# Four scaled-row buffers, slot-driven weight loads and unread products in a mixture-of-experts tower

**Trace summary.** The page is one execution under the profiler, slowest core; times in us unless marked ns, Lnnn a source line. Parts: engine busy times, 40 slices in busy tenths (PEclk is TensorE's granted clock), DMA queues, the critical chain, the costliest instruction groups (busy, mean ns, idle before and its releaser), DMA issues.

```text
span 307.7 us, 6586 instructions
## 1 busy us (share of the span) xinstructions
PE 270.6 (88%) x2721; PEld 207.3 (67%) x2721; DVE 197.2 (64%) x487; ACT 117.0 (38%) x193; POOL 107.6 (35%) x148
## 2 busy tenths in 40 slices
PE   6899989999898999887889899999999899899700
PEld 3888873654457653335789788888887788788600
DVE  4899539879899878997750566666655266465100
ACT  2454310235960151122104655555552454552100
POOL 9002014100000300000067438756667676634550
PEclk9599999999999999997959999999999799999965
DMA  7997000000001959300116527668787887654120
GB/s 257 317 409 300 3 0 0 2 1 0 2 0 26 373 177 335 139 0 0 38 54 176 197 63 223 209 193 254 213 268 233 258 262 250 238 117 99 14 22 7
DMA packets 18727, 44.11 MB, mean 143 GB/s; under 512 B 5001, under 2 KB 9994, under 8 KB 18698
## 3 DMA queue, kind: packets, MB, share of 16 engines
q1 hardware_dynamic: 13208, 39.97, 36.5%
q0 software_dynamic: 5120, 3.70, 7.6%
q10 hardware_dynamic: 370, 0.03, 0.1%
HBM read 40.07 MB, written 3.61 MB: 142 GB/s over the span
## 4 chain that ended last, share of the span: by engine, by line
PE 29%; DVE 21%; DMA 21%; POOL 13%; issue 8%; ACT 5%; POOLq 0%; SPq 0%; DVEq 0%; ACTq 0%
DMA out_h<-R,idx 20%; POOL out_h L449 11%; PE ps L1078 9%; DVE R L898 4%; PE ps L1129 3%; PE ps L1233 3%; PE ps L1026 3%; PE ps L1036 2%; POOL R L439 2%; DVE R L790 1%; DVE R L914 1%; ACT R L535 1%; DMA R<-in_wshift 1%; DVE bst L729 1%; PE ps L1196 1%
## 5 line engine op out<-in xcount | busy, mean ns | idle before, releaser
L449 POOL DMA_INDIRECT out_h<-R,idx x32 | 51.8, 1618 | 44.3 <-DMA out_h<-R,idx 30.4
L439 POOL DMA_INDIRECT R<-xrows,idx x32 | 38.3, 1197 | 60.6 <-DVE idx L977 51.3
L1000 DVE SCALAR_TENSOR_TENSOR xn<-ps,R 128x432 f32<-128x432 f32 x32 | 19.4, 608 | 45.9 <-ACT R L620 45.9
L1320 PE MATMUL ps<-R 128*128 128x144 f16 x576 | 44.6, 227 | 1.4 <-DVE R L993 1.4
L993 DVE SCALAR_TENSOR_TENSOR R<-ring,R 128x1536 f16<-128x1536 f32 (+1 forms) x32 | 41.9, 1352 | 3.0 <-POOL go L453 3.0
L1320 PEld LDWEIGHTS ps<-R 128*128 128x128 f16 x576 | 36.8, 98 | 4.3 <-DVE R L993 1.6
L601 ACT ACTIVATE R<-ring 128x1536 f16<-128x1536 f32 (+1 forms) x32 | 35.4, 1156 | 4.9 <-DMA ring<-in_wexp_gu 4.9
L620 ACT ACTIVATE R<-ps 128x432 f32<-128x432 f32 x32 | 17.0, 531 | 50.3 <-PE ps L1327 50.3
L1078 PE MATMUL ps<-XW,R 128*128 128x193 f32 (+1 forms) x144 | 29.3, 359 | 2.7 <-DVE XW L657 2.7
L1078 PEld LDWEIGHTS ps<-XW,R 128*128 128x128 f32 (+1 forms) x144 | 25.9, 208 | 4.6 <-DVE XW L657 3.1
L1339 PE MATMUL ps<-xn,ring 128*128 128x144 f32 x192 | 27.8, 295 | 1.3 <-issue 1.3
(11 more groups left out here) (207 smaller groups left out, 422.3 us busy)
## 6 DMA issues: line engine op xcount, KB each, us to landing
ring<-in_wexp_gu SPq DMA_DIRECT2D x16, 768.0 KB, 5.6
ring<-in_wexp_d SPq DMA_DIRECT2D x16, 576.0 KB, 4.0
ring<-in_wexp_last SPq DMA_DIRECT2D x16, 384.0 KB, 6.3
R<-in_xwin SPq DMA_DIRECT2D x7, 576.0 KB, 12.3
R<-in_wshift SPq DMA_DIRECT2D x7, 480.0 KB, 11.5
WS<-in_wshared SPq DMA_DIRECT2D x1, 864.0 KB, 17.0
xrows<-xn SPq DMA_DIRECT2D x1, 864.0 KB
out_h<-h SPq DMA_DIRECT2D x3, 288.0 KB, 2.3
```

The lines of the kernel that those rows point to most:

```text
L439: g.indirect_dma_start(xg[e][:, hh, :], None, xrows, bass.IndirectOffsetOnAxis(idx[:, 2 * e + hh:2 * e + hh + 1], 0)).then_inc(s_xg[e], 16)
L449: g.indirect_dma_start(out, bass.IndirectOffsetOnAxis(idx[:, 2 * e + hh:2 * e + hh + 1], 0), yo[:, e % 2, hh, :], None, compute_op=ALU.add ...
L1000: v.scalar_tensor_tensor(hT[:, e % 2, 3 * q:3 * q + 3, :], ps[:, 2 + q, 0:3 * CAP].rearrange("p (m t) -> p m t", m=3), 1.0 / (XSC * WSC), ...
L1320: t.matmul(ps[:, 2 * u + q, CAP * m:CAP * m + CAP], W[:, wx, c:c + 128], x[:, xx, 0, :], start=(m == 0 and y == 0), stop=False, skip_group ...
```

**Starting point.**

| what | value |
|---|---|
| median of three runs | 310.55 us (308.66 to 311.04) |
| the profiled execution | 309.83 us, span 307.7 us |
| busy share: TensorE, VectorE, ScalarE, GpSimd | 88%, 64%, 38%, 35% |
| chain that ended last: share of scatter transfers, of scatter issues | 20%, 11% |
| scatter issues on GpSimd | 32, from 181.5 to 298.7 us, median 1480 ns |
| bytes moved | 44.11 MB, mean 143 GB/s |

**Reference program.**

```python
t = t.transpose(0, 2, 4, 3, 5, 1).reshape(B, h * w, p * p * C5)
tn = (t - mu) * jax.lax.rsqrt(var + 1e-05) * ln_weight + ln_bias
h = jnp.einsum('bnk,dk->bnd', tn, proj_weight) + proj_bias
...
topk_score, topk_ids = jax.lax.top_k(scores.T, capacity)
xg = x[topk_ids]
gate = jax.nn.silu(jnp.einsum('ecd,efd->ecf', xg, Wg))
up = jnp.einsum('ecd,efd->ecf', xg, Wu)
out = jnp.einsum('ecf,edf->ecd', gate * up, Wd)
out = out * topk_score[..., None]
y = jnp.zeros((n, d), x.dtype).at[topk_ids.reshape(-1)].add(out.reshape(-1, d))
...
return y + shared
```

**Modification.** The scaled rows get four buffers instead of two; for the space, one of the gathered token tiles moves to another tensor and is gathered after the shared expert. G and R of an expert are sent when the low halves of the slot's former expert are made, and D when the former expert's down products are done; no weight load waits for a scatter any more. In the projection TensorE does three products that nobody reads after each of the first three weight sums of the first block.

```diff
--- before.py
+++ after.py
@@ -34,6 +34,7 @@
 GR = 2 * F + F
 SLOTS = 4
 SPLITS = 3
+YO = 4
 XSC = 256.0
 WSC = 2048.0
 ROUNDS = 15
@@ -161,12 +162,12 @@
         Ld = carve(E * 18)
         L1 = carve(18)
         Lr = carve(HC)
-        yo = R1[0:HC, o[0]:o[0] + 4 * C].rearrange("p (b h c) -> p b h c", b=2, h=2)
-        o[0] += 4 * C
-        xg = [R1[0:HC, o[0] + 2 * XR * k:o[0] + 2 * XR * (k + 1)].rearrange("p (h c) -> p h c", h=2) for k in range(4)]
-        o[0] += 8 * XR
-        xg += [R2[0:HC, 2 * XR * k:2 * XR * (k + 1)].rearrange("p (h c) -> p h c", h=2) for k in range(E - 4)]
-        assert 2 * XR * (E - 4) <= 2 * T + 2 * 384 + 3 * FSM * 384
+        yo = R1[0:HC, o[0]:o[0] + 2 * YO * C].rearrange("p (b h c) -> p b h c", b=YO, h=2)
+        o[0] += 2 * YO * C
+        xg = [R1[0:HC, o[0] + 2 * XR * k:o[0] + 2 * XR * (k + 1)].rearrange("p (h c) -> p h c", h=2) for k in range(3)]
+        o[0] += 6 * XR
+        xg += [R2[0:HC, 2 * XR * k:2 * XR * (k + 1)].rearrange("p (h c) -> p h c", h=2) for k in range(E - 3)]
+        assert 2 * XR * (E - 3) <= 2 * T + 2 * 384 + 3 * FSM * 384
         go = sb("go", [128, 1])
         xgT = R1[:, o[0]:o[0] + 4 * CAP].bitcast(f16).rearrange("p (b x k t) -> p b x k t", b=2, x=2, k=2)
         o[0] += 4 * CAP
@@ -365,20 +366,18 @@
                 sp.wait_ge(s_ysh, 3 * (n + 1))
                 sp.dma_start(out[384 * n:384 * (n + 1), :].rearrange("(i p) c -> p i c", p=128),
                              h[:, 3 * n:3 * n + 3]).then_inc(s_yd, 16)
-            for e in range(SLOTS, SLOTS + 2):
+            for e in range(SLOTS, E):
                 sp.wait_ge(s_lo, 2 * (e - SLOTS) + 2)
-                sp.wait_ge(s_xg[1], 32)
+                if e == SLOTS:
+                    sp.wait_ge(s_xg[1], 32)
                 weights(e, "G")
                 weights(e, "R")
-            for e in range(E - SLOTS):
-
-                sp.wait_ge(s_add[0], 16 * (e + 1))
-                sp.wait_ge(s_add[1], 16 * (e + 1))
-                weights(e + SLOTS, "D")
-                if e + SLOTS + 2 < E:
-                    sp.wait_ge(s_lo, 2 * (e + 2) + 2)
-                    weights(e + SLOTS + 2, "G")
-                    weights(e + SLOTS + 2, "R")
+                if e >= SLOTS + 2:
+                    sp.wait_ge(s_ed, e - SLOTS - 1)
+                    weights(e - 2, "D")
+            for e in range(E - 2, E):
+                sp.wait_ge(s_ed, e - SLOTS + 1)
+                weights(e, "D")
 
         @block.gpsimd
         def _(pool):
@@ -447,14 +446,14 @@
                     pool.wait_ge(s_add[1], e * 16)
                 for hh in range(2):
                     g.indirect_dma_start(out, bass.IndirectOffsetOnAxis(idx[:, 2 * e + hh:2 * e + hh + 1], 0),
-                                         yo[:, e % 2, hh, :], None, compute_op=ALU.add).then_inc(s_add[hh], 16)
+                                         yo[:, e % YO, hh, :], None, compute_op=ALU.add).then_inc(s_add[hh], 16)
 
             gather(0)
             g.memset(go[:], 0.0).then_inc(s_go, 1)
-            for e in range(1, 4):
+            for e in range(1, 3):
                 gather(e)
             pool.wait_ge(s_ysh, NT)
-            for e in range(4, 6):
+            for e in range(3, 6):
                 gather(e)
             pool.wait_ge(s_yd, 48)
             for e in range(E):
@@ -979,11 +978,11 @@
             def outputs(e):
 
                 dve.wait_ge(s_yt, e + 1)
-                if e >= 2:
-                    dve.wait_ge(s_add[0], (e - 1) * 16)
-                    dve.wait_ge(s_add[1], (e - 1) * 16)
+                if e >= YO:
+                    dve.wait_ge(s_add[0], (e - YO + 1) * 16)
+                    dve.wait_ge(s_add[1], (e - YO + 1) * 16)
                 for hh in range(2):
-                    last = v.tensor_scalar(yo[:, e % 2, hh, :], ps[0:HC, 6, 256 * hh:256 * hh + C],
+                    last = v.tensor_scalar(yo[:, e % YO, hh, :], ps[0:HC, 6, 256 * hh:256 * hh + C],
                                            xg[e][:, hh, C + e:C + e + 1], None, ALU.mult)
                 last.then_inc(s_yo, 1)
 
@@ -1060,6 +1059,9 @@
                          skip_group_check=True).then_inc(s_tok, 1)
 
             bias_sums(0)
+            for s in range(1, 4):
+                pe.wait_ge(s_acc, s)
+                keep_busy(6, 3)
             for j in range(NJ):
                 n = ROWS[j]
                 pe.wait_ge(s_wc, j + 1)
```

**Estimate beforehand.** The prediction took TensorE to set the pace at the start and successive scatters to set the expert stage's end. It summed 310.5 - 3 (start) - 4 (scatters) = 303.5 us, with a range of 298 to 309.5 us.

**Outcome.** Change in run time: -2.9%.

The changed kernel took 301.68 us (median of seven executions, 298.02 to 306.35) against 309.27 us before (308.46 to 311.04); the ratio is 0.9713, with an interval of 0.9663 to 0.9764. Three of the seven took 306.1 to 306.4 us, and the ratio is formed without them; with them the means are 302.8 us after and 309.5 us before. The profiled execution took 298.02 us, with a span of 296.0 us in place of 307.7. It is the fastest of the seven, while the one profiled before (309.83 us) is near its median; so differences between the two traces are larger than the gain on average, which by the ratio is 2.87% of 309.27, or 8.9 us.

The account below looks back on a forecast made before the run.

Parts of the forecast that it names:

- the two places: The start, where TensorE sets the pace, and the expert stage, whose end is set by scatters running one behind the other.
- the one for the start: First patch block: unread products fill TensorE's 2.75 us wait; if the clock stays up, about 3.0 us come off.
- the one for the scatters: Expert stage: loads end several experts sooner, so perhaps two or three more scatters land in about 3.2 us; some 4 us.
- The mechanism in the expert stage: Expert stage: each landing releases weight loads into the next scatter, which lands in 5.14 us, against 3.22 us without loads.
- TensorE, not the last to finish, gives nothing directly: Expert stage: ScalarE's 4.9 us weight waits and VectorE's buffer waits go, but TensorE adds no direct gain.

**Why the prediction was right, and where its terms were off.**

The main cause of the gain is that the weight loads no longer start at the landing of a scatter. The kernel before with the new loads alone took 0.9843 of its time (0.9773 to 0.9913); the changed kernel with the old loads put back took 0.9997 (0.9942 to 1.0051), with its four buffers and unread products still there; the kernel before without the loads of experts 4 to 15 took 0.9764. The changed kernel itself took 0.9713 (0.9663 to 0.9764), 301.68 us against 309.27. The gain does not come in every execution: with the new loads and four buffers but without the unread products, a traced execution took 307.28 us, with scatters 8.58 us apart.

**The total.** 303.5 us was forecast, with 298 to 309.5 as the range; 301.68 us was measured. The direction and the two places were right. That the total came so close is in part luck: of its two terms the one for the start was probably too large and the one for the scatters too small, and its base of 310.5 us was the median of three executions where seven gave 309.27.

**The mechanism in the expert stage: right.** The forecast said that each landing sends a burst of loads straight into the next scatter. With the loads of experts 4 to 15 left out the scatters came 7.30 us apart and waited for no landing; with the loads tied to the landings, three kernels had 8.12 to 8.30 us per step over the first ten; with the loads tied to free slots, four had 7.34, 7.39, 7.98 and 8.58. Late weights did not set the steps: in the trace before, TensorE first stood still behind them at 237 us, and from 188 to 230 us the scatters had been 7.5 to 8.9 us apart. The Trainium skill ("DMA: Bandwidth & Descriptors", section "Queues, rings and completion order") says that a DMA engine takes turns between the queues that have work, a packet at a time. By that a scatter has to share the engines with loads that are queued already; the traces agree so far as, before the change, landings on the chain of 4.66 to 6.61 us stand against 3.2 us where no loads are left. No run here tells taking turns from waiting behind the whole burst.

**The size of that gain and where it falls: off.** The prediction had 4 us, from two or three more scatters at the end that meet no loads, because the loads end sooner. Between the two traces (the changed kernel's is of its fastest execution) the stage shrank by 8.07 us, and it came from the front: the first ten steps took 73.4 us in place of 82.75, 9.3 us less, while the last five took 33.98 us in place of 32.72, as they now wait for rows. The new loads by themselves gave 1.57% of 309.7 = 4.9 us (2.7 to 7.0).

**"TensorE, not the last to finish, gives nothing directly": wrong.** Once the scatters kept up, TensorE's 7.30 us per expert set the end: 68% of the chain lies on it after the change, 29% before. Of TensorE's waits for ScalarE, 3.6 us before, 0.5 us are left in the changed kernel; the rest stood behind late weights. Had it stayed, the end would presumably have come later; no run shows this alone.

**The gain at the start: right in kind, probably too large on average.** The prediction took 3.0 us, as if the clock fell in that wait every time. Between the two traces it was 2.84 us. But in the four kernels traced without the unread products the first 18 products took 6.11, 6.07, 4.76 and 3.21 us, a mean of 5.04, against 3.16 us in each of the four with them: 1.9 us. The kernel before with the products alone took 0.9938 (0.9901 to 0.9976), which is 1.9 us as well, with 0.7 to 3.1 us as its interval; so 3.0 us is unlikely but not excluded. The Trainium skill ("TensorE: Matmul & The Clock Gate", section "Part 1: The HAM clock gate") says that the monitor behind the clock is not reset when a kernel starts, so that the moment of a change varies; the four values, 3.21 to 6.11 us, agree with that. They also go with the length of the wait ahead of the block (1.73 to 2.75 us), and no run tells the two apart.

**The four buffers: not settled.** With two in place of four the changed kernel took 0.9845 (0.971 to 0.998) of the time before, and no scaling waited for a landing in its trace. With four, but the old loads, it took 0.9997. With the new loads alone and two buffers, five scalings waited 7.0 us in all, behind two late landings. So the buffers can help after a late landing, but no run measured by how much, and four buffers alone were not tried. The new loads alone (1.57%) and the products alone (0.62%) add up to less than the 2.87% of the whole; the intervals are too wide to say whether the buffers are the rest.

**What to carry to other kernels.**

When a transfer's completion both releases the next small transfer and triggers a large one, the two can meet step after step (before the change 13 of the 15 experts' scatters that follow another waited for its landing, 30.4 us in all); trigger the large one by what it really needs, the free slot. They may still meet in some executions, so time several. Judge that by the interval between the small transfers and by what ends their waits, and expect the engine that feeds them to become the limit as soon as they keep up. Filler products in a wait are worth the mean over executions, so look at several traces before counting the full price of a low clock.

**What the runs showed of the hardware that was not expected.**

TensorE's granted clock in its first block went with the wait ahead of it: after 2.74 and 2.75 us it was at half for the whole block (6.07 and 6.11 us for 18 products), after 2.52 us for part of it (4.76 us), after 1.73 us not at all (3.21 us). With the nine unread products in the wait, the idle stretch ahead of them was 0.53 to 1.27 us, and the clock was 1.00 in all four traces.

Late landings still occur with loads by free slots: 7.48 and 8.45 us with the new loads alone and 8.17 us in the changed kernel without the unread products, longer than any between 196 and 250 us before the change (6.61 us). The latter had steps of 8.58 us in the one trace taken of it. What brings scatters and loads together in one execution and not in another is open.
